# Attention's last projection in four score banks, and products of no use in PE's waits during the norms

## The chip, the cores and the metric

The kernel runs on one core of a Trainium2 chip. The metric is the device time of one execution in microseconds (us). Engines are named as the profile names them: PE (TensorE; PEld its weight loads), DVE (VectorE), ACT (ScalarE), POOL (GpSimd), SP (SyncE, which issues the DMAs).

## The reference, cut to what matters

The input `x` has 4 images of 192 channels and 32x32 positions, in float32. Three blocks follow one another, each added to its input:

```python
x = x + _L0_conv_ref(_gn(x), ...)        # selective scan in four directions, layer norm, gelu
t = _to_tokens(x)                        # 4 x 1024 tokens of 192 channels
t = t + _L1_attn_ref(_ln_t(t), Wqkv, Wproj, bproj, alpha)
t = t + _L1_ffn_ref(_ln_t(t), gate_w, gate_b, w1, b1, w2, b2)   # 4 experts, top 2, hidden 768
```

`_ln_t` subtracts a token's mean over its 192 channels and divides by the square root of its variance plus 1e-5. Attention has 6 heads of 32 channels, and its weights are a relu, not a softmax:

```python
attn = einsum('bhqd,bhkd->bhqk', q, k) * scale
a = relu(attn); a = a / (a.sum(-1, keepdims=True) + 1e-5)
attn = alpha * a + (1.0 - alpha) * attn / N
out = einsum('bhqk,bhkd->bhqd', attn, v)      # then out @ Wproj.T + bproj
```

The second summand is linear in `attn`, so it is computed without the square of scores, as q times (k transposed times v). The kernel calls that part `lin`, the first part `o`, and projects their sum.

## The kernel before, in words

`build` calls five stages, each in a block of its own: the scan (`ssm_phase`), a norm (`norm_phase` named `scan_norm`), attention (`attention_phase`), a second norm (`ffn_norm`) and the experts (`ffn_phase`). Within a block every engine has its own instruction list, in the order in which the code issues it; lists meet only at semaphores, and a stage starts when the engines have ended the one before. Channels lie on partitions: 192 are split into 128 and 64 (`CT`), so nearly every step comes twice, and an image is 1024 columns, two halves of 512. `xy` holds all four images.

**A norm.** Two images form a set `s`. `means(s)` multiplies by a matrix of 1/192, four column groups of 32 side by side (PE, L827); `copy_mean` moves the result out (ACT, L883); `widen` spreads a row over 128 partitions with the constant `spread` (PE, L838); `centre` subtracts (DVE, L961); `squares` (ACT, L892); `variances(s)` multiplies the squares like the means (PE, L854); `invert` takes a logarithm and an exponential (ACT, L899 and L901); the result is widened again, and `scale` multiplies (DVE, L970). The first norm has four sets: sets 0 and 1 normalise the scan's output, which then gets a gelu (ACT, L910) and the residual (DVE, L979; semaphore `added`, eight steps), and sets 2 and 3 normalise that sum for attention. The second norm has two sets, and at its end ACT and POOL split the experts' weights into a high and a low part (L915, L949). PE's order is: means and widening of sets 0 and 1, variances 0, widening, variances 1, widening; then means 2, widening, variances 2, means 3, widening, widening of set 2's deviations, variances 3, widening.

**Attention.** `B * NH` = 24 heads, each with 8 tiles of 128 keys. PE's list goes by steps `g` of two tiles: the scores of the next two tiles into one of two score tensors `pscore` (two banks each, L1159), projection jobs of this or the next image placed at fixed steps (`jobs_at`) in two banks `pj`, then the weighted sums of tiles 2g and 2g+1 into `pav` (L1172). The relu of a tile runs on ACT (L1274), for tiles 1 and 5 of a head on DVE (L1381). A score may overwrite its banks when the relu of the tile two before has run. When a head's 8 tiles are summed, ACT copies `pav` to `raw` (L1280). DVE normalises heads in pairs, in four steps spread over the next pair's relus (`normalise`): add 1e-5 to the denominators (L1393), the reciprocal in two halves of 256 columns (L1398), and the scaling by alpha and the reciprocal into `o` (L1406). Then `o[0] + lin[0]` is added on POOL (L1320) after four heads, and `o[1] + lin[1]` on DVE after all six (`finish_heads`, L1414). The projection is four jobs, channel part by half (L1219), each with two products (128 rows of `o[0]`, 64 rows of `o[1]`) and an addition of the bias and of the stage's input on DVE (L1373). For images 0 to 2 these jobs lie among the next image's heads. For the last image nothing is left to lie among: after the last weighted sums come the last pair's normalisation, the addition, and the four jobs, and SP stores the result (`store_x2`, L1132).

Of the kernel before, what the change touches and what calls it, by code (L numbers as in the profile page):

```python
# [6 lines left out]
ALU = mybir.AluOpType  # L7
# [3 lines left out]
B, C, HH, WW = 4, 192, 32, 32  # L11
L = HH * WW
# [19 lines left out]
DMA = 16  # L32
# [703 lines left out]
def norm_phase(nc, io, xy, name, x1=None, loads=(), splits=()):  # L736
# [5 lines left out]
    with ExitStack() as ctx:  # L742
# [73 lines left out]
        @block.tensor  # L816
        def _(pe):
            pe.wait_ge(ready, 2)

            def means(s):  # L820
                if s >= SETS:
                    pe.wait_ge(added, (s - SETS + 1) * CS)
                if s:
                    pe.wait_ge(mean_copied, s)
                for i, (_, n) in enumerate(CT):
                    for g in range(CS):
                        last = nc.tensor.matmul(pm[32 * g:32 * g + 32, :], mean_w[0:n, :], source(i, s * CS + g),  # L827
                                                start=(i == 0), stop=(i == 1))
                last.then_inc(mean_done, 1)

            def widen(s, src, w_index):
                for j in range(IMG):
                    w = w_index(s * IMG + j)
                    if w >= 3:
                        pe.wait_ge(*wide_used(w - 3))
                    for h in range(2):
                        g = 2 * j + h
                        last = nc.tensor.matmul(wide[w % 3][:, h * HALF:(h + 1) * HALF], spread[32 * g:32 * g + 32, g, :],  # L838
                                                src[32 * g:32 * g + 32, :], start=True, stop=True)
                    last.then_inc(wide_full, 1)  # L840

            def widen_means(s):
                if s == 0:
                    pe.wait_ge(spread_in, DMA)
                pe.wait_ge(mean_copied, s + 1)
                widen(s, mean, wide_mean)

            def variances(s):
                pe.wait_ge(sq_done, (s + 1) * IMG)
                if s:  # L850
                    pe.wait_ge(rstd_done, s)
                for i, (_, n) in enumerate(CT):
                    for g in range(CS):
                        last = nc.tensor.matmul(pv[32 * g:32 * g + 32, :], mean_w[0:n, :], sq[s % n_sq][i][:, g * HALF:(g + 1) * HALF],  # L854
                                                start=(i == 0), stop=(i == 1))
                last.then_inc(var_done, 1)

            def widen_rstds(s):
                pe.wait_ge(rstd_done, s + 1)
                widen(s, rstd, wide_rstd)  # L860

            for s in range(0, rounds * SETS, 2):
                means(s)
                widen_means(s)
                if s == 0:
                    means(s + 1)
                    widen_means(s + 1)
                    variances(s)
                else:
                    variances(s)  # L870
                    means(s + 1)
                    widen_means(s + 1)
                widen_rstds(s)
                variances(s + 1)
                widen_rstds(s + 1)
# [130 lines left out]
def attention_phase(nc, io, xy, x1, x2, w_high, w_low):  # L1006

    with ExitStack() as ctx:
# [6 lines left out]
        def sem(n):  # L1015
# [35 lines left out]
        s_full, relu_act, relu_dve, av_done, raw_done, den_done, rden_done, o_done, o_lin0, o_lin1, x2_stored = (sem(n) for n in (  # L1051
            "s_full", "relu_act", "relu_dve", "av_done", "raw_done", "den_done", "rden_done", "o_done", "o_lin0", "o_lin1",
            "x2_stored"))
        block = ctx.enter_context(nc.Block())


# [2 lines left out]
        def jobs_at(g, slot):  # L1059

            b, m = divmod(g, STEPS)
            out = []
            if slot == 0:
                if 1 <= b <= B and PROJ_AT <= m < PROJ_AT + 4:
                    out.append((b - 1, ("proj", *divmod(m - PROJ_AT, 2))))
                if b < B and KVD_AT <= m < KVD_AT + 2:
                    out.append((b, ("kvd", m - KVD_AT)))
                if b < B and LIN_AT <= m < LIN_AT + 4:
                    out.append((b, ("lin", *divmod(m - LIN_AT, 2))))
                if b + 1 < B and QK_AT <= m < QK_AT + 8:  # L1070
                    out.append((b + 1, QK[m - QK_AT]))
            elif b + 1 < B and KV_AT <= m < KV_AT + KT:
                out.append((b + 1, ("kv", m - KV_AT)))
            return out

        FIRST = [(0, kind) for kind in QK] + [(0, ("kv", t)) for t in range(KT)]
        TAIL = B * STEPS + PROJ_AT
        ORDER = FIRST + [job for g in range(TAIL + 4) for slot in range(2) for job in jobs_at(g, slot)]
        NUMBER = {job: number for number, job in enumerate(ORDER)}

        def full(job):
# [18 lines left out]
        @block.sync  # L1100
        def _(sp):
            for i, (c0, n) in enumerate(CT):
                sp.dma_start(wp[i][:], io["wproj"][c0:c0 + n, :]).then_inc(w_in, DMA)
                sp.dma_start(bp[i][:], io["bproj"][c0:c0 + n, :]).then_inc(w_in, DMA)
                sp.dma_start(lin_c[i][:], io["alpha_c"][c0:c0 + n, :]).then_inc(al_in, DMA)
            sp.dma_start(alpha[:], io["alpha"].to_broadcast([128, NH])).then_inc(al_in, DMA)

            def stack_head(head):

                b, h = divmod(head, NH)  # L1110
                i, r = divmod(h * HD, 128)
                if h * HD % 128 == 0:
                    sp.wait_ge(q_low, b * 4 + i * 2 + 2)
                    for half in range(2):
                        sp.wait_ge(*used((b, ("qk", 1, i, half))))
                if head >= SLOTS:
                    sp.wait_ge(s_full, (head - SLOTS + 1) * KT)
                for j in range(2):
                    for part in range(4):
                        t = (hi, lo)[part % 2 if j == 0 else part // 2]  # L1120
                        sp.dma_start(stack[j][head % SLOTS][part * HD:(part + 1) * HD, :],
                                     t[j][i][r:r + HD, :]).then_inc(stacked[head % SLOTS], DMA)

            def load_x1(b):
                for i, (c0, n) in enumerate(CT):
                    sp.dma_start(xr[i][:], x1[b, c0:c0 + n, :]).then_inc(xr_in, DMA)

            def store_x2(b):
                for half in range(2):
                    sp.wait_ge(*used((b, ("proj", 1, half))))  # L1130
                for i, (c0, n) in enumerate(CT):
                    sp.dma_start(x2[b, c0:c0 + n, :], xy[i][:, bcols(b)]).then_inc(x2_stored, DMA)  # L1132

            for head in range(B * NH):
                stack_head(head)
                b, h = divmod(head, NH)
                if head == SLOTS - 1:
                    load_x1(0)
                elif h == NH - 2 and b:
                    store_x2(b - 1)  # L1140
                    load_x1(b)
            store_x2(B - 1)
            sp.wait_ge(x2_stored, B * 2 * DMA)
# [3 lines left out]
        def _(pe):  # L1147
# [79 lines left out]
            for g in range(B * STEPS):  # L1227
# [6 lines left out]
                weighted(2 * g + 1)  # L1234
                for b, kind in jobs_at(g, 1):
                    job(b, kind)
            for g in range(TAIL, TAIL + 4):
                for b, kind in jobs_at(g, 0):
                    job(b, kind)


        @block.scalar
# [81 lines left out]
        def _(dve):  # L1324
# [61 lines left out]
            def normalise(pair, step):  # L1386
# [12 lines left out]
                else:  # L1399
                    dve.wait_ge(rden_done, (pair + 1) * 2)  # L1400
                    for g, half in PAIR:
# [5 lines left out]
                                                       alpha[q:q + HD, h:h + 1], rden[r:r + HD, :],  # L1407
                                                       ALU.mult, ALU.mult).then_inc(o_done, 1)

            def finish_heads(b):  # L1410
                dve.wait_ge(o_done, (b + 1) * NH * 2)
                for half in range(2):
                    dve.wait_ge(*used((b, ("lin", 1, half))))
                nc.vector.tensor_tensor(o[1][:], o[1][:], lin[1][:], ALU.add).then_inc(o_lin1, 1)  # L1414

            for b, kind in FIRST:
                job(b, kind)
            for g in range(TAIL + 5):
                if g < B * STEPS:
                    relu(2 * g)  # L1420
                    relu(2 * g + 1)
                if g:
                    for slot in range(2):
                        for b, kind in jobs_at(g - 1, slot):
                            job(b, kind)
                if g >= KT:
                    pair, step = divmod(g - KT, KT)
                    if step < 4 and pair < B * NH // 2:
                        normalise(pair, step)
                if g and g % STEPS == 4 and g // STEPS <= B and g >= STEPS:  # L1430
                    finish_heads(g // STEPS - 1)
                if g % STEPS == TOKENS_AT and g // STEPS + 1 < B:
                    tokens(g // STEPS + 1)


E = 4
# [428 lines left out]
```

## Time and profile before

| | us |
|---|---|
| median of 3 runs (2562.6 to 2571.97) | 2565.43 |
| the profiled execution | 2568.91 |
| its span | 2567.1 |

| engine | busy us | share of the span |
|---|---|---|
| PE | 2256.6 | 88% |
| DVE | 1680.9 | 65% |
| POOL | 1288.5 | 50% |
| ACT | 1058.5 | 41% |

The mean granted clock of TensorE over the span is 0.948 of full speed. Busy shares are means over stages that differ: the scan takes the first 1403 us, the first norm 80, attention some 465, the second norm 44.5 and the experts the last 574.

### The profile page before, as it was taken

The page shows a single profiled execution, that of the slowest core. Times are in us where ns is not written, and L with a number is a line of the kernel's source. Part 1 is how long each engine was busy: PE and PEld are TensorE (multiplying, and loading weights), DVE is VectorE, ACT ScalarE, POOL GpSimd, SP SyncE. Part 2 cuts the span into 40 slices and gives each one's busy share as a digit, 9 for nine tenths or more (in the row PEclk, how much of TensorE's full clock was granted, in tenths as well). Part 3 has the DMA queues.
Part 4 walks back from the last instruction along what each step waited for, and adds up shares of the span by engine and source line. Part 5 has one row for each costly group of instructions (what it writes and reads, how often), then busy time and mean ns, then how long its engine had stood idle before and what let it go on. Part 6 is the DMA issues. An engine that isn't in the chain of part 4 may idle for free. (4 is left out here: it accounts for less than half of the span.)

```text
span 2567.1 us, 26838 instructions
## 1 busy us (share of the span) xinstructions
PE 2256.6 (88%) x9522; PEld 984.5 (38%) x9522; DVE 1680.9 (65%) x1276; ACT 1058.5 (41%) x1190; POOL 1288.5 (50%) x546
## 2 busy tenths in 40 slices
PE   7987899887899778997777589999986899999998
PEld 3432243332333223332221145454431455555554
DVE  4799999999999999999997635554553310111111
ACT  3455454445555445544442544454442321111121
POOL 0699999899998999989995000000001200000000
PEclk9999999989999999999999589999995899999999
DMA  3211112221111221111311342322313101010100
GB/s 87 49 44 42 33 42 48 47 56 33 42 35 42 57 51 42 34 41 33 71 37 28 85 97 50 91 56 68 82 42 102 40 25 49 25 49 25 49 25 12
DMA packets 43314, 126.06 MB, mean 49 GB/s; under 512 B 11240, under 2 KB 12200, under 8 KB 42792
## 3 DMA queue, kind: packets, MB, share of 16 engines
q1 hardware_dynamic: 43176, 124.32, 19.7%
q8 instruction: 75, 1.23, 0.2%
q14 instruction: 63, 0.52, 0.1%
HBM read 32.99 MB, written 9.50 MB: 17 GB/s over the span
## 5 line engine op out<-in xcount | busy, mean ns | idle before, releaser
L704 POOL TENSOR_TENSOR hc<-hst,bc 128x1024 f32<-128x1024 f32 x384 | 908.0, 2384 | 107.6 <-DVE hst L641 102.7
L641 DVE TENSOR_TENSOR_SCAN hst<-pda,dbu 128x1024 f32<-128x1024 f32 x384 | 875.5, 2280 | 5.9 <-DVE dbu L632 4.8
L495 ACT ACTIVATE pda<-pda,a_neg 128x1024 f32<-128x1024 f32 x384 | 416.1, 1086 | 432.6 <-PE pda L328 429.3
L632 DVE TENSOR_TENSOR dbu<-pdtu,bc 128x1024 f32<-128x1024 f32 x384 | 462.1, 1203 | 51.7 <-PE pdtu L315 51.2
L328 PE MATMUL pda<-pdt,sel 128*128 128x512 f32 x768 | 291.6, 462 | 112.2 <-DVE hst L641 111.3
L315 PE MATMUL pdtu<-pdu,sel 128*128 128x512 f32 x768 | 309.5, 485 | 61.5 <-DVE dbu L632 58.8
L356 PE MATMUL py<-hc,ssum 128*32 128x256 f32 x3072 | 345.2, 522 | 16.2 <-POOL hc L704 15.6
L1755 DVE SCALAR_TENSOR_TENSOR termA<-pA,b,gA 128x1024 f32<-128x1024 f32 x16 | 20.6, 1285 | 462.7 <-PE pB L1616 451.5
L1662 ACT ACTIVATE hid<-ph,b 128x1024 f32<-128x1024 f32 x96 | 106.9, 1113 | 440.5 <-PE ph L1600 440.5
L328 PEld LDWEIGHTS pda<-pdt,sel 128*128 128x128 f32 x768 | 119.7, 196 | 369.3 <-DVE hst L641 269.3
L302 PE MATMUL pz<-xy,wbc 128*128 (+1 forms) x480 | 221.7, 549 | 7.5 <-ACT bc L463 2.4
L315 PEld LDWEIGHTS pdtu<-pdu,sel 128*128 128x128 f32 x768 | 131.6, 199 | 203.1 <-DVE dbu L632 159.3
L1172 PE MATMUL pav<-a,vx 128*64 128x512 f32 x768 | 193.5, 604 | 0.0
L1274 ACT ACTIVATE a<-pscore 128x1024 f32<-128x1024 f32 x144 | 144.2, 1022 | 107.4 <-PE pscore L1159 106.6
L1613 PE MATMUL pA<-hid,w 128*128 128x512 f32 x384 | 182.2, 597 | 0.5 <-DVE gp L1699 0.5
L1600 PE MATMUL ph<-xh,w1h 128*128 (+1 forms) x380 | 158.7, 418 | 4.0 <-ACT hid L1662 3.6
L1600 PE MATMUL ph<-xh,w1l 128*128 (+1 forms) x380 | 148.8, 392 | 0.0
L1320 POOL TENSOR_TENSOR o<-o,lin 128x1024 f32<-128x1024 f32 x4 | 9.5, 2371 | 253.1 <-DVE o L1406 253.1
L1381 DVE TENSOR_SCALAR a<-pscore 128x1024 f32<-128x1024 f32 x48 | 58.6, 1220 | 116.9 <-PE pscore L1159 116.6
L356 PEld LDWEIGHTS py<-hc,ssum 128*32 128x32 f32 x3072 | 64.9, 110 | 169.0 <-issue 125.1
L302 PEld LDWEIGHTS pz<-xy,wbc 128*128 128x128 f32 x480 | 79.9, 196 | 102.8 <-issue 77.1
L1159 PE MATMUL pscore<-stack 128*128 128x512 f32 x384 | 112.7, 414 | 1.3 <-ACT a L1274 1.3
(224 smaller groups left out, 2440.1 us busy)
## 6 DMA issues: line engine op xcount, KB each, us to landing
pdt<-tH SPq DMA_DIRECT2D x48, 256.0 KB, 3.7
pdt<-tL SPq DMA_DIRECT2D x48, 256.0 KB, 4.3
pdu<-spW SPq DMA_DIRECT2D x48, 256.0 KB, 3.8
pdu<-spL SPq DMA_DIRECT2D x48, 256.0 KB, 4.3
stack<-hi SPq DMA_DIRECT2D x64, 128.0 KB, 2.4
stack<-lo SPq DMA_DIRECT2D x64, 128.0 KB, 2.4
gA<-gates_scratch SPq DMA_DIRECT2D x16, 512.0 KB, 4.2
udup<-xy SPq DMA_DIRECT2D x24, 256.0 KB, 4.7
```

The lines of the kernel that those rows point to most:

```text
L302: mm = nc.tensor.matmul(out, wbc[i][:, k, j, :, :], x_cols(i, b + nb, k, 2 * half + q), start=(i == 0), stop=(i == 1))
L315: last = nc.tensor.matmul(pdtu[:, half * HALF:(half + 1) * HALF], sel[:, 2 * s + cg, :].bitcast(F32R), pdu[pair][:, ki, half * HALF:(half ...
L328: last = nc.tensor.matmul(pda[u % 2][:, half * HALF:(half + 1) * HALF], sel[:, 2 * s + cg, :].bitcast(F32R), pdt[pair][:, ki, half * HALF: ...
L356: last = nc.tensor.matmul(py[32 * g:32 * g + 32, q * (HALF // 2):(q + 1) * (HALF // 2)], ssum[:, s, :], v, start=False, stop=(q == 1 and p ...
L495: nc.scalar.activation(pda[u % 2][:], pda[u % 2][:], ACT.Exp, scale=a_neg[:, g:g + 1]).then_inc(decay_done, 1)
L632: nc.vector.tensor_tensor(dbu[u % 3][:], pdtu[:], bc[:, k, 0, :], ALU.mult).then_inc(dbu_done, 1)
L641: nc.vector.tensor_tensor_scan(o(hst[u % NH_ST]), o(pda[u % 2]), o(dbu[u % 3]), 0.0, ALU.mult, ALU.add).then_inc(scan_done, 1)
L704: nc.gpsimd.tensor_tensor(hc[u % N_HC][:], hst[u % NH_ST][:], bc[:, k, 1, :], ALU.mult).then_inc(hc_done, 1)
L1172: last = nc.tensor.matmul(pav[head % 2][half * 64:half * 64 + 64, :], vx[b % 2][:, t, h, :], a[n % 4][:, half * HALF:(half + 1) * HALF], s ...
L1274: nc.scalar.activation(a[n % 4][:], pscore[n % 2][:], ACT.Relu).then_inc(relu_act, 1)
L1600: last = nc.tensor.matmul(ph[:, half * HALF:(half + 1) * HALF], w[:, e, t * 128:(t + 1) * 128].bitcast(F32R), x[:, bass.ds(b * L + half * ...
L1613: nc.tensor.matmul(pA[e % 2][:, half * HALF:(half + 1) * HALF], w2[:, e, t, 0:128], hid[n % 3][:, half * HALF:(half + 1) * HALF], start=(t ...
```

## The change

In attention the last image's projection leaves the jobs and becomes a function of its own at the end of PE's list. The four results are held open in the four banks of the score tensors; first come the four products with `o[0]` and the four with `lin[1]`, then, after a wait for the last head's scaling, the four with `o[1]`. So `o[1] + lin[1]` is no longer added on DVE for the last image. The last pair of heads is normalised head by head: the first at step 93, between the relus, the second at the end. The additions of bias and input read the score banks, and SP waits for them.

In the norms PE gets products whose results nobody reads: a 128x128 by 128x512 float32 product of the constant `spread` with itself, into the bank that the next means or variances overwrite. Each waits for a semaphore of the chain.

```diff
+            def fill(bank, signal, count, times=1):
+                pe.wait_ge(signal, count)
+                for _ in range(times):
+                    nc.tensor.matmul(bank[:], spread[:, 0, :], spread[:].rearrange("p g c -> p (g c)"), start=True, stop=True)
             def means(s):
+                if s == 2:
+                    fill(pm, norm_done, 2)
+                    fill(pm, norm_done, 3, 2)
+                    fill(pm, norm_done, 4, 2)
+                    fill(pm, gelu_done, 2)
+                    for n in range(1, CS):
+                        fill(pm, added, n)
                 if s >= SETS:
                     pe.wait_ge(added, (s - SETS + 1) * CS)
...
             def widen_means(s):
+                if s == 1:
+                    fill(pv, cen_done, 1)
+                    fill(pv, sq_done, 1)
                 pe.wait_ge(mean_copied, s + 1)
                 widen(s, mean, wide_mean)
             def variances(s):
+                if s >= SETS:
+                    pe.wait_ge(rstd_done, s)
+                    fill(pv, cen_done, s * IMG + 1)
+                    fill(pv, sq_done, s * IMG + 1)
                 pe.wait_ge(sq_done, (s + 1) * IMG)
...
-                if 1 <= b <= B and PROJ_AT <= m < PROJ_AT + 4:
+                if 1 <= b < B and PROJ_AT <= m < PROJ_AT + 4:
...
             def store_x2(b):
-                for half in range(2):
-                    sp.wait_ge(*used((b, ("proj", 1, half))))
+                if b == B - 1:
+                    sp.wait_ge(last_added, 4)
+                else:
+                    for half in range(2):
+                        sp.wait_ge(*used((b, ("proj", 1, half))))
...
-            for g in range(TAIL, TAIL + 4):
-                for b, kind in jobs_at(g, 0):
-                    job(b, kind)
+            def last_projection():
+                pe.wait_ge(o_lin0, B)
+                for half in range(2):
+                    pe.wait_ge(*used((B - 1, ("lin", 1, half))))
+                for x, part, first, last in ((0, o[0], True, False), (1, lin[1], False, False), (1, o[1], False, True)):
+                    if last:
+                        pe.wait_ge(o_done, B * NH * 2)
+                    for i, (c0, m) in enumerate(CT):
+                        for half in range(2):
+                            mm = nc.tensor.matmul(pscore[i][0:m, half * HALF:(half + 1) * HALF], wp[x][:, c0:c0 + m],
+                                                  part[:, half * HALF:(half + 1) * HALF], start=first, stop=last)
+                            if last:
+                                mm.then_inc(last_full, 1)
+            last_projection()
...
+            def normalise_one(g):
+                pair = LAST_PAIR
+                dve.wait_ge(raw_done, pair * 2 + g + 1)
+                for half in range(2):
...
+                    nc.vector.tensor_scalar(den[r:r + HD, :], raw[g][q + HD:q + 2 * HD, :], 1e-5, None,
+                                            ALU.add).then_inc(den_done, 1)
+                dve.wait_ge(den_done, pair * 4 + 2 * (g + 1))
+                r = 2 * g * HD
+                nc.vector.reciprocal(rden[r:r + 2 * HD, :], den[r:r + 2 * HD, :]).then_inc(rden_done, 1)
+                dve.wait_ge(rden_done, pair * 2 + g + 1)
...
+                for half in range(2):
...
+                    nc.vector.scalar_tensor_tensor(o[i][c:c + HD, half * HALF:(half + 1) * HALF], raw[g][q:q + HD, :],
+                                                   alpha[q:q + HD, h:h + 1], rden[r:r + HD, :],
+                                                   ALU.mult, ALU.mult).then_inc(o_done, 1)
+            def last_residual():
+                dve.wait_ge(xr_in, B * 2 * DMA)
+                for i, (_, m) in enumerate(CT):
+                    for half in range(2):
+                        dve.wait_ge(last_full, 2 * i + half + 1)
+                        cols = slice((B - 1) * L + half * HALF, (B - 1) * L + (half + 1) * HALF)
+                        nc.vector.scalar_tensor_tensor(xy[i][:, cols], pscore[i][0:m, half * HALF:(half + 1) * HALF], bp[i][:],
+                                                       xr[i][:, half * HALF:(half + 1) * HALF], ALU.add, ALU.add).then_inc(last_added, 1)
...
-            for g in range(TAIL + 5):
+            for g in range(B * STEPS + 1):
...
-                    if step < 4 and pair < B * NH // 2:
+                    if step < 4 and pair < LAST_PAIR:
                         normalise(pair, step)
-                if g and g % STEPS == 4 and g // STEPS <= B and g >= STEPS:
+                if g == B * STEPS - KT // 2 + 1:
+                    normalise_one(0)
+                if g and g % STEPS == 4 and g >= STEPS:
                     finish_heads(g // STEPS - 1)
...
+            normalise_one(1)
+            last_residual()
```

## Rows read from the trace of the kernel before

**Rows 1.** Sums by stage, two norms: stretch, length, busy by engine, PE clock, DMA.
```profile
1403.00:1483.00 80.00, 46.91 (x192) 7.82 (x192) 45.95 (x42) 37.78 (x42) 4.99 (x2) 0.52 0.33 90
...
1948.50:1993.00 44.50, 23.41 (x96) 3.70 (x96) 18.52 (x18) 17.98 (x17) 13.29 (x2) 0.50 0.42 130
```

**Rows 2.** Timeline, attention's end: start us, us, engine, line, operation, idle before, releaser.
```profile
1917.61 0.60 ACT L1280 ACTIVATE raw<-pav 128x512 f32<-128x512 f32 x1 [2.12 <-PE pav L1172]
1918.24 1.77 DVE L1393 TENSOR_SCALAR den<-raw 32x512 f32<-32x512 f32 x4 [5.99 <-ACT raw L1280]
1920.05 3.36 DVE L1398 RECIPROCAL rden<-den 128x256 f32<-128x256 f32 x2
1923.45 3.06 DVE L1406 SCALAR_TENSOR_TENSOR o<-raw,alpha,rden 32x512 f32<-32x512 f32 x4
1926.54 1.22 DVE L1414 TENSOR_TENSOR o<-o,lin 64x1024 f32<-64x1024 f32 x1
...
1927.90 15.64 PE L1219 MATMUL pj<-o,wp 128*128 128x512 f32 x16 [10.34 <-DVE o L1414]
...
1943.58 0.74 DVE L1373 SCALAR_TENSOR_TENSOR xy<-pj,bp,x1r 64x512 f32<-64x512 f32 x1 [3.05 <-PE pj L1219]
...
1948.66 1.28 ACT L917 ACT_TABLE_LOAD   x1 [30.45 <-PEq L1008]
```

**Rows 3.** PE by stretch: stretch, length, busy (records), granted clock, DMA share, GB/s.
```profile
1426.00:1428.00 2.00, 2.00 (x16) 0.65 0.00 0
...
1430.00:1432.00 2.00, 0.79 (x8) 0.71 0.00 0
...
1920.00:1922.00 2.00, 0.00 (x0) 1.00 0.00 0
1922.00:1924.00 2.00, 0.00 (x0) 0.59 0.00 0
...
1928.00:1944.00 16.00, 15.54 (x16) 0.50 0.00 0
...
2014.00:2016.00 2.00, 2.00 (x7) 0.87 0.00 0
```

**Rows 4.** Timeline of PE, experts: the same product form at either clock.
```profile
2011.49 3.46 PE L1613 MATMUL pA<-hid,w 128*128 128x512 f32 x4 [0.46 <-DVE gp L1699]
...
2018.75 1.88 PE L1613 MATMUL pA<-hid,w 128*128 128x512 f32 x4
```

**Rows 5.** Timeline, the last two heads of attention.
```profile
1905.13 2.37 POOL L1320 TENSOR_TENSOR o<-o,lin 128x1024 f32<-128x1024 f32 x1 [92.15 <-DVE o L1406]
...
1906.92 0.60 ACT L1280 ACTIVATE raw<-pav 128x512 f32<-128x512 f32 x1 [1.32 <-PE pav L1172]
...
1911.03 1.22 DVE L1381 TENSOR_SCALAR a<-pscore 128x1024 f32<-128x1024 f32 x1 [4.73 <-PE pscore L1159]
...
1912.79 1.20 PE L1159 MATMUL pscore<-stack 128*128 128x512 f32 x4
...
1913.91 3.65 PE L1172 MATMUL pav<-a,vx 128*64 128x512 f32 x16
```

**Rows 6.** Groups by line, first norm, DVE: one operation on 128 and on 64 partitions.
```profile
L961 DVE TENSOR_TENSOR xy<-xy,scan_norm_wide 128x1024 f32<-128x1024 f32 x4 | 4.9, 1213 | 9.3 <-PE scan_norm_wide L838 9.3
...
L961 DVE TENSOR_TENSOR xy<-xy,scan_norm_wide 64x1024 f32<-64x1024 f32 x4 | 4.8, 1206 | 0.0
```

**Rows 7.** Timeline of the norms.
```profile
1415.18 2.09 PE L838 MATMUL scan_norm_wide<-scan_norm_mean,scan_norm_spread 32*128 32x512 f32 x8 [1.21 <-ACT scan_norm_mean L883]
...
1429.65 1.14 PE L838 MATMUL scan_norm_wide<-scan_norm_rstd,scan_norm_spread 32*128 32x512 f32 x8 [1.48 <-ACT scan_norm_rstd L901]
...
1435.36 9.16 DVE L979 TENSOR_TENSOR scan_norm_x<-xy,scan_norm_x 128x1024 f32<-128x1024 f32 x8
...
1440.03 3.80 PE L827 MATMUL scan_norm_pm<-scan_norm_x,scan_norm_mean_w 128*32 128x512 f32 x16 [9.24 <-DVE scan_norm_x L979]
...
1979.61 13.29 POOL L949 TENSOR_TENSOR w1l<-w,w1h 128x3072 fp32r<-128x3072 f32 x2 [72.11 <-ACT w1h L915]
```

More of the change, by code:

```diff
@@ L1053, in attention_phase @@
             "x2_stored"))
+        last_full, last_added = sem("last_full"), sem("last_added")
         block = ctx.enter_context(nc.Block())
@@ L1076, in attention_phase @@
         FIRST = [(0, kind) for kind in QK] + [(0, ("kv", t)) for t in range(KT)]
-        TAIL = B * STEPS + PROJ_AT
-        ORDER = FIRST + [job for g in range(TAIL + 4) for slot in range(2) for job in jobs_at(g, slot)]
+        LAST_PAIR = B * NH // 2 - 1
+        ORDER = FIRST + [job for g in range(B * STEPS) for slot in range(2) for job in jobs_at(g, slot)]
         NUMBER = {job: number for number, job in enumerate(ORDER)}
@@ L1408, in normalise @@
                                                        ALU.mult, ALU.mult).then_inc(o_done, 1)
+            def normalise_one(g):
+                pair = LAST_PAIR
+                dve.wait_ge(raw_done, pair * 2 + g + 1)
+                for half in range(2):
+                    q = half * 2 * HD
+                    r = (2 * g + half) * HD
+                    nc.vector.tensor_scalar(den[r:r + HD, :], raw[g][q + HD:q + 2 * HD, :], 1e-5, None,
[4 more added lines that the diff above has]
+                dve.wait_ge(rden_done, pair * 2 + g + 1)
+                h = 2 * (pair % (NH // 2)) + g
+                i, c = divmod(h * HD, 128)
+                for half in range(2):
+                    q = half * 2 * HD
+                    r = (2 * g + half) * HD
+                    nc.vector.scalar_tensor_tensor(o[i][c:c + HD, half * HALF:(half + 1) * HALF], raw[g][q:q + HD, :],
[9 more added lines that the diff above has]
+                                                       xr[i][:, half * HALF:(half + 1) * HALF], ALU.add, ALU.add).then_inc(last_added, 1)
             def finish_heads(b):
```

## The prediction

> **What bounds the kernel now.** I read the page first (PE busy 88% of the span, one core), then the chain of waits: it reaches back only to 1993 us, where the experts' stage begins, so it says nothing of the stages before. They are separate blocks, and a stage starts when the one before has ended; so I took sums by stage, the granted clock in short stretches, and the timeline where PE stands idle. The two norms take 80 and 44.5 us at a mean clock of 0.52 and 0.50, which is the lower of TensorE's two levels, 1.2 of 2.4 GHz, nearly throughout [rows 1]. At the end of attention the timeline shows a plain chain: the last weighted product has ended, ACT copies it out, DVE adds 1e-5 (1.77), inverts (3.36), scales (3.06), adds `lin` (1.22), and only then PE projects: idle 10.34, then 16 records in 15.64 us; the last residual ends at 1944.32, and the next stage's first instruction stands at 1948.66 [rows 2]. In that pause PE's clock went from full to half (full at 1920 to 1922, 0.59 in the next two us) and stayed at half for the whole projection [rows 3]. What becomes shorter here, or in a norm, comes off the end one for one.
>
> **The change, part by part.** All sums are made in the trace of the profiled execution (2568.9 us, of which 2567.1 span); it is 3.5 us above the median of the runs, 2565.4, and the difference is then taken from the median.
>
> *A product's price.* A 128x512 f32 product is two records on PE. Four records took 1.88 us at full clock and 3.46 at half [rows 4]; without the 0.16 by which the last outlasts the next one's start, a product is 0.86 at full and 1.73 at half.
>
> *The early head.* `normalise_one(0)` comes on DVE behind ACT's copy that ends at 1907.52 [rows 5]. It is half of the pair's small steps and one reciprocal over 64 partitions and 512 columns. No such row exists. If time goes by columns it is 3.36, like the two of 256; if by partitions, 1.7. A 64x1024 operation takes 1206 ns and a 128x1024 one 1213 [rows 6], so I take columns: 0.89 + 3.36 + 1.53 and 0.1 for the hand-overs = 5.9 us, until 1913.4. In DVE's queue the relu of tile 189 stands behind it; it ran at 1911.03 [rows 5], so it comes 2.4 us later and ends at 1914.7. `score(191)` waits for that relu, and behind it in PE's queue stand all the last weighted products. Of the two scores in the row at 1912.79 (1.20 us), the second began half a microsecond later, near 1913.3; now it begins at 1914.7. So the last weighted product ends 1.4 us later, at 1919.0 instead of 1917.56. Bounds: 0 (reciprocal by partitions: the relu is ready near 1913) to 2.4. The cover is the slack that PE has in front of that score; nothing else hides it.
>
> *The last head.* The copy ends at 1919.7, and DVE needs 5.9 again: 1925.6. Before, from copy to first projection it was 9.7 (1918.21 to 1927.90) [rows 2]: the other head's half and the addition of `lin` (1.22) are gone.
>
> *PE meanwhile.* Eight products need only `o[0]` and `lin[1]`. POOL finished `o[0]` at 1907.50 [rows 5] and the banks are free once the last relus have been weighted, so PE starts at 1919.0 with no pause: 8 x 0.86 = 6.9, until 1925.9. DVE is ready at 1925.6, so PE itself is late next. The four products with `o[1]` take 3.4, until 1929.3. DVE's additions (0.74 each) follow product by product; the last ends near 1930.1. Before: 1944.3. That is **-14.2**: 12.2 from the projection (3.4 for 15.64), 3.5 from what stands between the copy and its dependent part (6.2 for 9.7), 1.4 given back at the relu.
> The clock is the doubtful term. Full held for some 5 us after the last product of before [rows 3], and now PE has no such pause. If it falls before the last four, they take 6.9: end at 1933.6, -10.7. If all twelve ran at half: 20.8 from 1919.0, end at 1940.6, -3.7. I take full, as nearest to the row at 1920 to 1922.
> The new wait on SP (`last_added`) stands where two waits on the projection stood, with the same two stores behind it and nothing else; cost nothing. ACT and POOL do the same as before.
>
> *Two products ahead of the second widening, in both norms.* PE was idle 1.21 us there [rows 7]. Two products at half are 3.5, so that widening, and with it centring and variances, comes 2.2 later; at full 1.7, so 0.5 later. In return PE now has no pause from the first widening through the variances. I expect the clock to rise in there: in this trace it rose near 1427.5, in a stretch where PE was busy throughout [rows 3]. At full the variances take 1.9 less (half of 3.80), a widening 0.95 less (2.09 against 1.14 [rows 7]). Between +2.2 (no rise) and -2.4 (rise at the start) I take -0.5 for each norm, the rise in mid-stretch. The first norm's chain carries it on to attention, the second's to the weights' split on POOL, which ends the stage [rows 7].
>
> *Nine products ahead of the third means.* They wait for norms, gelus and additions, and the means for the last of eight additions, which ended at 1440.0 after 9.16 us [rows 7]. The first can run at 1430.8, behind the last widening; the next two wait for the third norm, two operations of 1.15 us before the additions begin, so 1433.1. From there PE has no pause at half clock: 8 x 1.73, until 1446.9, +6.9. At full they wait for the norms and are over at 1440.6, +0.6. If the clock rises behind two of them, as it did behind the four records at 2011.49 (3.46 us; 0.87 at 2014 to 2016 [rows 3, 4]), two are paid at half and six at full: until 1441.7, +1.7. Means and widening at full then return 1.9 + 0.95: -1.15 for this part. Bounds -2.3 to +6.9.
>
> *Four products in the later variances.* Each pair is tied to centred and squared tiles that come ahead of what the variances wait for; late by 0 to 1.73 per pair. If the clock holds, means, widenings and variances of the last two sets give 7.5 back (three groups at 1.9, two at 0.95); if it falls again, as it did by 1431 after one pause of 1.48 us [rows 3, 7], nothing. I take +0.85: half clock again, and one pair late by half a product.
>
> Norms: -0.5 - 0.5 - 1.15 + 0.85 = **-1.3**. With -14.2 it is **-15.5**: 2553.4 on the profiled scale, **2549.9** on the median's.
>
> **A row and a rule.** Sixteen records of the projection kept PE busy for 15.64 us without a pause, and the clock stood at half before, during and after them [rows 2, 3]; near 1427.5 another such stretch did lift it [rows 3]. The Trainium skill, "TensorE: Matmul & The Clock Gate", section on the clock gate, says that the default state is throttled and that activity releases the throttle. By that rule alone the added products would bring full clock and hold it, and the time would be that of the first rival; by the row they may bring nothing, which is the third.
>
> **Rivals.**
> *The clock holds through the norms.* For it: products now sit in most pauses. Against: one pause of 1.48 us was enough for a fall. It gives the 7.5 above and saves the 0.85: -15.5 - 8.35 = -23.9, 2541.5.
> *The gain at the tail is cut.* The last four at half (-10.7), or a longer delay at the relu (+1), and norms in which the products cost what they bring (0): -10 to -11, 2555. For it: the projection's records of 64 rows did not lift the clock in 15.64 us [rows 2], and eight of the twelve are of that kind. That is within 0.5%.
> *The useless products stand in the way.* One mechanism: PE takes its queue in order, and if the clock does not answer, each is 1.73 in front of a useful one. 2.2 twice, 6.9, and 1.73 in one of the later pairs: +13.0 in the norms. It decides where the tail brings less than that: with the tail's twelve also at half, -3.7, the sum is +9.3, 2574.7; with the relu at its bound (+1.0) and the other pair late as well it is +12.0. With the tail at full it is -1.2. For it: both norms stood at half for all but some 3 us. Against: the trace's clock rose in the densest of their stretches [rows 3].
> *No useful overlap* (the eight early products held by something else): PE would start at 1925.6 with 12 at half and end at 1947.2: +2.9, against which stands that every operand was there at 1907.5 [rows 5].
>
> **How the numbers follow.** 0.5%, about what a measurement of this kernel tells from no change, is 12.8 us. Forecast 0.61, nine tenths of it beyond 12.8; clock holds 0.16; tail cut 0.15; the last two together 0.08, of which 0.03 slower by over 0.5%. Faster 0.55 + 0.16 = 0.71, slower 0.03, same 0.26. The forecast's own range is 2546 to 2554; to hold 8 in 10 it reaches down to the first rival and up over the second: 2541 to 2559.
>
> **What would show it.** Right: in the tail PE without a pause after the last weighted product, twelve products in about 10.3 us, the granted clock 1.0 until 1929, the next stage's first instruction 14 us earlier; the relu of tile 189 near 1913.4 and `score(191)` waiting for DVE; in the norms a clock above 0.6 on average. Wrong: records of the projection at over 0.8 us each; means(3rd) later by more than 2 us at half clock; a reciprocal of 64 partitions at 1.7 us; a stage that starts with a wait that is not there now.

## The result, and the profile after

The changed kernel takes 2549.07 us (median of 4 runs, 2545.46 to 2551.32) against 2566.35 for the kernel before (4 runs), so the medians differ by 17.3 us. The ratio estimated from these runs is 0.9922, 95% interval 0.9904 to 0.994; it is not the quotient of the two medians (0.9933), and taken by itself it says 20 us less (15 to 25). The forecast was 2549.9. The two profiled executions differ by 18.9 us of span. From the first DMA issue or first instruction of each stage in both traces:

| stage | before, us | after, us | difference | forecast |
|---|---|---|---|---|
| scan | 1403.3 | 1405.1 | +1.8 | 0 |
| first norm | 79.4 | 70.8 | -8.6 | -0.8 |
| attention | 466.0 | 452.6 | -13.4 | -14.2 |
| second norm | 44.6 | 44.2 | -0.4 | -0.5 |
| experts | 573.9 | 575.5 | +1.6 | 0 |

The first and last rows are the same code in both kernels; the scan alone took 1399.7 to 1407.5 us over all the executions profiled below. So a stage's length in a trace says more about a part than the total does. The total came out where it was forecast although one term was far too small.

Sums by stage of the kernel after, the columns as in [rows 1]:

```profile
1405.00:1475.90 70.90, 50.66 (x222) 12.26 (x222) 45.94 (x42) 37.51 (x41) 5.00 (x2) 0.80 0.37 101
...
1928.40:1972.60 44.20, 23.30 (x100) 4.37 (x100) 18.51 (x18) 17.98 (x17) 13.29 (x2) 0.58 0.44 131
```

The granted clock of the first norm is 0.80 where it was 0.52. PE is busy longer (50.66 for 46.91) and the stage is shorter.

The end of attention in the timeline after, beside [rows 2, 5]:

```profile
1900.06 0.60 ACT L1318 ACTIVATE raw<-pav 128x512 f32<-128x512 f32 x1 [1.32 <-PE pav L1196]
...
1901.60 3.35 DVE L1459 RECIPROCAL rden<-den 64x512 f32<-64x512 f32 x1
...
1906.52 1.22 DVE L1419 TENSOR_SCALAR a<-pscore 128x1024 f32<-128x1024 f32 x1
...
1907.80 0.73 PE L1183 MATMUL pscore<-stack 128*128 128x512 f32 x2 [1.14 <-DVE a L1419]
...
1912.05 3.85 PE L1272 MATMUL pscore<-o,wp 128*128 128x512 f32 x8
1912.17 0.60 ACT L1318 ACTIVATE raw<-pav 128x512 f32<-128x512 f32 x1 [2.57 <-PE pav L1196]
...
1915.82 3.84 PE L1272 MATMUL pscore<-lin,wp 64*128 64x512 f32 x8
...
1917.09 1.52 DVE L1466 SCALAR_TENSOR_TENSOR o<-raw,alpha,rden 32x512 f32<-32x512 f32 x2
...
1919.59 3.84 PE L1272 MATMUL pscore<-o,wp 64*128 64x512 f32 x8
...
1922.61 1.60 DVE L1477 SCALAR_TENSOR_TENSOR xy<-pscore,bp,x1r 64x512 f32<-64x512 f32 x2 [0.25 <-PE pscore L1272]
```

PE goes from the weighted sums straight into three groups of four products (eight records each), without a pause. DVE has the last head's scaling ready at 1918.61, and PE comes to the products that need it at 1919.59. From the last copy's start to the last residual's end it is 12.0 us; before it was 26.7 (1917.61 to 1944.32). The relu at 1906.52 shows the price of the early head: the score behind it waits for DVE, which it did not before.

PE's granted clock over those twelve products:

```profile
1912.00:1924.00 12.00, 11.43 (x26) 1.00 0.00 0
```

The first norm after, PE's timeline (the products of no use are L824):

```profile
1433.17 9.21 PE L824 MATMUL scan_norm_pm<-scan_norm_spread 128*128 128x512 f32 x16 [0.41 <-DVE xy L990]
1442.32 2.06 PE L840 MATMUL scan_norm_pm<-scan_norm_x,scan_norm_mean_w 128*32 128x512 f32 x16
1445.10 1.14 PE L851 MATMUL scan_norm_wide<-scan_norm_mean,scan_norm_spread 32*128 32x512 f32 x8 [0.72 <-ACT scan_norm_mean L903]
1448.76 4.08 PE L824 MATMUL scan_norm_pv<-scan_norm_spread 128*128 128x512 f32 x4 [2.52 <-DVE xy L981]
1452.97 2.77 PE L874 MATMUL scan_norm_pv<-scan_norm_sq,scan_norm_mean_w 128*32 128x512 f32 x16
1455.67 2.06 PE L840 MATMUL scan_norm_pm<-scan_norm_x,scan_norm_mean_w 128*32 128x512 f32 x16
...
1466.32 2.06 PE L874 MATMUL scan_norm_pv<-scan_norm_sq,scan_norm_mean_w 128*32 128x512 f32 x16 [1.08 <-ACT scan_norm_sq L912]
...
1469.85 1.14 PE L851 MATMUL scan_norm_wide<-scan_norm_rstd,scan_norm_spread 32*128 32x512 f32 x8 [1.47 <-ACT scan_norm_rstd L921]
```

Means that took 3.80 at half clock [rows 7] take 2.06, and so do the last variances. The row at 1448.76 is the one to look at: two useless products at half clock, 4.08 us, and they end just before the variances at 1452.97, whose operands ACT has only then. They delay nothing, and within the variances the clock rises:

```profile
1453.00:1455.00 2.00, 2.00 (x12) 0.63 0.00 0
1455.00:1457.00 2.00, 2.00 (x20) 1.00 0.00 0
```

### The profile page after: what moved, and what is told of

It is laid out like the page before. It is cut to its first block and busy times, and to the rows that moved or that the text cites. A ratio compares the mean times of both kernels' runs of the same rounds, so it can differ in the third digit from the quotient of the medians.

```text
span 2548.2 us, 26915 instructions
## 1 busy us (share of the span) xinstructions
PE 2256.8 (89%) x9564; PEld 991.4 (39%) x9564; DVE 1682.3 (66%) x1275; ACT 1058.7 (42%) x1190; POOL 1288.3 (51%) x546
## 5 line engine op out<-in xcount | busy, mean ns | idle before, releaser
L356 PEld LDWEIGHTS py<-hc,ssum 128*32 128x32 f32 x3072 | 65.1, 111 | 170.3 <-issue 125.2
```

The source lines that it names most:

```text
L356: last = nc.tensor.matmul(py[32 * g:32 * g + 32, q * (HALF // 2):(q + 1) * (HALF // 2)], ssum[:, s, :], v, start=False, stop=(q == 1 and p ...
```

## The experiments

Each was timed against the kernel before on its own chip; intervals are at 95%. Where a gain is given beside a ratio, it goes by the ratio. Stage lengths are read from each run's trace, one execution of each kernel.

### One part at a time

The tail without the products of no use, and the products with the tail of before:

```diff
 tail_only: the changed kernel, without
-                if s == 2:
-                    fill(pm, norm_done, 2)
...
-                if s == 1:
-                    fill(pv, cen_done, 1)
-                    fill(pv, sq_done, 1)
...
-                if s >= SETS:
-                    pe.wait_ge(rstd_done, s)
-                    fill(pv, cen_done, s * IMG + 1)
-                    fill(pv, sq_done, s * IMG + 1)
 products_only: the kernel before, with those lines
```

> Leaves out all products of no use in the norms; the tail of attention as changed. Theory (the parts add, and the norms' share is what the trace after showed): the tail alone brings 13.3 us, the time is 13 below before (ratio 0.995), the first norm takes 79 to 80 us again and the second 44.2 to 44.6, the last twelve products take 11.3 us. Rival (the norms' gain in the trace after was the luck of one execution, and they bring 1.3 as predicted): the tail brings the rest of the measured 17.3, so 16 below before, and the stretch from the last head's copy to the last residual is over 14 us shorter.

> The kernel before with the products of no use in both norms, the tail of attention as before. Theory: the first norm takes 70 to 75 us instead of 79.4, the second 43 to 44.5 instead of 44.6, the time is 4 to 9 below before (ratio 0.9965 to 0.998). Rival (the clock holds only by luck, on the mean 1.3 gained): first norm 76 to 80 us, time within 2 us of before. Third theory (the products mostly stand in the way): up to 4 slower.

Measured: tail alone 2554.93 us (11 runs), ratio 0.9954 (0.994 to 0.9969), 12 us less; from the last copy to the last residual 12.0 us as in the changed kernel, first norm 79.8, second 44.5. Products alone 2560.3 us (12 runs), ratio 0.9975 (0.9961 to 0.9988), 6 us less; first norm 73.1, second 42.7. So the parts add up within their intervals, both intervals exclude no change, and about two thirds of the gain are the tail's. The norms' share was not the luck of one execution: the rival of the first run (16 less from the tail alone) lies just outside its interval, which ends at 15.4, and the first norm without the products is back at 79.8. The sign in the trace that this rival named, over 14 us less from the last copy to the last residual, does not tell the two apart: it is 14.7 here and in the changed kernel, and the whole of attention is 13.1 shorter, as the last copy comes later. The rival of the second run (within 2) lies outside its interval too, which begins at 3.

### The early head one step later

```diff
-                if g == B * STEPS - KT // 2 + 1:
+                if g == B * STEPS - KT // 2 + 2:
                     normalise_one(0)
```

> The changed kernel with the early head's normalisation one step later on DVE, behind the relu of tile 189 instead of ahead of it. Theory (the relu's delay is on the path, and DVE is ready before PE has done its eight products either way): the last head's copy starts 1.3 us earlier counted from attention's start (435.0 instead of 436.3), DVE is ready less than 1 us before PE, and the last residual ends 1.3 us earlier; time 1 to 1.5 below the changed kernel. Rival (the delay is hidden, or the later head holds up the last one on DVE by more than PE's slack): no change or up to 1 us slower.

Timeline of that kernel, the same stretch:

```profile
1896.66 0.60 ACT L1318 ACTIVATE raw<-pav 128x512 f32<-128x512 f32 x1 [1.32 <-PE pav L1196]
...
1900.77 1.22 DVE L1419 TENSOR_SCALAR a<-pscore 128x1024 f32<-128x1024 f32 x1 [4.73 <-PE pscore L1183]
...
1902.53 1.19 PE L1183 MATMUL pscore<-stack 128*128 128x512 f32 x4
...
1907.36 0.60 ACT L1318 ACTIVATE raw<-pav 128x512 f32<-128x512 f32 x1 [2.13 <-PE pav L1196]
1907.98 0.87 DVE L1455 TENSOR_SCALAR den<-raw 32x512 f32<-32x512 f32 x2 [0.17 <-ACT raw L1318]
```

Both scores stand in one row again. From the copy of head 22 to that of head 23 it is 10.70 us, in the changed kernel 12.11, before 10.69: the early head cost 1.4 us and this takes it back. DVE is free 0.17 us before the last copy ends, and nothing is late behind. Counted from attention's start the copy came at 435.9 and not 435.0: attention up to head 22 took 1.1 us longer in this execution than in that of the changed kernel, so that measure misled and the distance between copies decides. Time: 2544.26 us (6 runs), ratio 0.9919 (0.9904 to 0.9934), which by itself can't be told from the changed kernel's.

### What the early start is worth, and what lifts the clock there

```diff
 wait_first: the changed kernel
             def last_projection():
+                pe.wait_ge(o_done, B * NH * 2)
                 pe.wait_ge(o_lin0, B)
 wait_first_by_bank: the same, and
-                for x, part, first, last in ((0, o[0], True, False), (1, lin[1], False, False), (1, o[1], False, True)):
-                    for i, (c0, m) in enumerate(CT):
-                        for half in range(2):
+                for i, (c0, m) in enumerate(CT):
+                    for half in range(2):
+                        for x, part, first, last in ((0, o[0], True, False), (1, lin[1], False, False), (1, o[1], False, True)):
```

> The changed kernel with the wait for the last head's scaling ahead of all twelve products instead of ahead of the last four: the same work in the same order, no early start. Theory A (the early start is worth the eight products' time at full clock and keeps the clock): PE idles 6.6 us in front, the clock falls to half within the twelve, which take 17 to 21 us instead of 11.3, and the last residual ends 12 to 17 us later than in the changed kernel. Theory B (the clock does not matter here, only the overlap): the twelve take 11.3 us at full clock and the last residual ends 6.7 us later.

> The twelve products all behind the wait for the last head, as in the run with the wait first, but ordered bank by bank: o[0] (128 rows), lin[1] and o[1] (64 rows each) for one bank, then the next, so that products of 128 and of 64 rows alternate as in the projection of before. Theory (the order of operands decides whether the clock rises: four products of 128 rows in a row lifted it, alternating ones left it at half for 15.6 us): the granted clock stays at 0.5 from the first product to the last, the twelve take 21.5 to 23 us instead of 13.4, the last residual ends 8 to 10 us later than with the wait first. Rival (it rises in any dense stream, and before it was chance): 13 to 15 us.

PE's timeline with the wait first, then its clock in the first and in the other products:

```profile
1919.85 5.90 PE L1273 MATMUL pscore<-o,wp 128*128 128x512 f32 x8 [6.54 <-DVE o L1467]
1925.68 3.84 PE L1273 MATMUL pscore<-lin,wp 64*128 64x512 f32 x8
1929.45 3.84 PE L1273 MATMUL pscore<-o,wp 64*128 64x512 f32 x8
```

```profile
1919.80:1925.70 5.90, 5.85 (x9) 0.63 0.00 0
1925.60:1933.00 7.40, 7.40 (x17) 1.00 0.00 0
```

and ordered bank by bank, its first rows and its clock:

```profile
1921.81 2.07 PE L1271 MATMUL pscore<-o,wp 128*128 128x512 f32 x2 [6.54 <-DVE o L1465]
1923.81 2.07 PE L1271 MATMUL pscore<-lin,wp 64*128 64x512 f32 x2
1925.68 3.92 PE L1271 MATMUL pscore<-o,wp 64*128 64x512 f32 x4
```

```profile
1921.80:1944.30 22.50, 22.49 (x24) 0.50 0.00 0
```

With the wait first: 2553.75 us (4 runs), ratio 0.9948 (0.9931 to 0.9965). From the last copy to the last residual it is 20.7 us, 8.7 later than in the changed kernel. Neither theory holds as it was stated: the pause of 6.54 us did cost the clock (A), but the first four products, of 128 rows, brought it back, so the twelve took 13.4 and not 17 to 21. Ordered bank by bank the same twelve took 22.5 us at half clock from first to last, and the last residual came 9.1 us later than with the wait first, as expected. The one run took 2570.8 us, within the spread of the kernel before (2558.9 to 2573.8, 11 runs), so the time says no more than that.

PE was busy throughout in both, so density alone does not decide. Two traces more stand on the side of the order: in the kernel before and in the products alone the tail alternates as well, and both stood at 0.50 over 15.64 us. The order changes two things, though, the rows of successive products and how often they add into one bank, and no run changes one alone. At the start of attention in the kernel before, products of 128 rows add six times into one bank, and the clock did rise there, so the rows are the likelier of the two:

```profile
1490.00:1492.00 2.00, 2.00 (x6) 0.50 0.00 0
1492.00:1494.00 2.00, 2.00 (x8) 0.93 0.00 0
```

Those are another form of product, one record each, and the wait first was traced once. So that the rows are the cause is likely and not shown.

### Which products bring the norms' gain, and by what

```diff
 second_widening_only: the changed kernel, without the nine and the four
 later_sets_only: the changed kernel, without the two ahead of the second widening
 small_products: the changed kernel, with
-                    nc.tensor.matmul(bank[:], spread[:, 0, :], spread[:].rearrange("p g c -> p (g c)"), start=True, stop=True)
+                    nc.tensor.matmul(bank[:, 0:16], spread[:, 0, :], spread[:, 0, 0:16], start=True, stop=True)
```

> The changed kernel with the two products ahead of the second widening alone, none in the third means and the later variances. Theory (the gain of the first norm lies in its later sets, which the nine and four products keep at full clock): the first norm takes 78 to 80 us, as without products, the second 42.7 to 44.2; time 13 below before. Rival (the early products start it and the clock then holds by itself): first norm 75 or less.

> The changed kernel without the two products ahead of the second widening, with the nine and the four in the later sets. Theory: the first norm takes 70 to 72 us, that is 8 below the 79.4 and 79.8 without any, the second 44.5; time 20 below before. Rival (the nine only pay for themselves, as predicted: -0.3): first norm 78 to 79.5.

> The changed kernel with every product of no use cut from 512 columns to 16, at the same places behind the same waits. Theory (what they bring is the granted clock, and PE's work is what lifts it): the first norm takes 79 to 80 us at a mean clock of 0.5 to 0.55 and the second 44.5, as with none; time 13 below before. Rival (the waits themselves help, by keeping PE's queue further on): first norm 71 to 75 us, second under 44.

| run | time, us | ratio (interval) | first norm, us | its clock | from its second means on, us | second norm, us |
|---|---|---|---|---|---|---|
| tail alone | 2554.93 | 0.9954 (0.994 to 0.9969) | 79.8 | 0.52 | 72.9 | 44.5 |
| two only | 2557.75 | 0.9958 (0.994 to 0.9976) | 76.3 | 0.63 | 72.1 | 42.7 |
| nine and four only | 2547.93 | 0.9937 (0.9913 to 0.996) | 72.1 | 0.74 | 65.2 | 44.5 |
| all, 16 columns | 2556.83 | 0.9952 (0.9936 to 0.9968) | 81.1 | 0.52 | 74.2 | 43.3 |
| all | 2549.07 | 0.9922 (0.9904 to 0.994) | 70.8 | 0.80 | 65.1 | 44.2 |

The intervals of the times overlap, so the traces have to tell these kernels apart, and they need one correction. The clock at the very start of the stage differs between executions. The first means, ahead of every product of no use, with the tail alone and with the two only:

```profile
1402.91 3.79 PE L833 MATMUL scan_norm_pm<-xy,scan_norm_mean_w 128*32 128x512 f32 x16 [1.78 <-DVE scan_norm_eps L960]
```

```profile
1402.10 2.06 PE L833 MATMUL scan_norm_pm<-xy,scan_norm_mean_w 128*32 128x512 f32 x16 [1.76 <-DVE scan_norm_eps L963]
```

So with the two only, the second means begin 2.7 us sooner after the stage's start, and the products have no part in that. The column "from its second means on", from the start of the second set's means to the end of the stage, leaves it out; for the kernel before it is 72.5.

The last row but one is the control: the same waits with hardly any work behind them, and the first norm is 1.3 us longer than with none, its clock 0.52 in both. Its sums of PE, beside those of the tail alone:

```profile
1405.50:1486.60 81.10, 55.53 (x222) 0.52 0.32 89
```

```profile
1402.70:1482.50 79.80, 47.27 (x192) 0.52 0.31 90
```

So what the products bring is the clock, and it takes their work. The later sets carry nearly all of it, as expected: from the second means on, the nine and four alone take 7.7 us off, all together 7.8, and the two early ones alone 0.8. The 76.3 of that run, which neither expectation had (78 to 80, or 75 and less), is the stage's start. No run keeps the four without the nine.

The second norm of the control, 43.3 instead of 44.5, was not expected; the means of its second set ran in 2.66 us, part of them at full clock, so the clock rose there without the products' work in this execution. In the changed kernel the same means, which stand ahead of the products there too, took 3.80 us in one trace and 2.66 in the other, and the second norm 44.2 and 42.7. So at one place of one list the clock can rise in one execution and not in the next, and like beside like the two products bring 0.3 (44.2 for 44.5) or 0.6 (42.7 for 43.3).

### More products, and the later head

```diff
 more_products: the kernel with the later head, and
             def variances(s):
...
+                elif s and n_sq == 1:
+                    fill(pv, rstd_done, s)
+                    fill(pv, sq_done, s * IMG + 1)
...
             def widen_rstds(s):
+                if s != 2:
+                    fill(pm, mean_copied, s + 1)
```

> The changed kernel with the early head one step later on DVE and with more products of no use: one behind each variances (but the third set's) ahead of the widening of its deviations, in both norms, and two ahead of the second norm's second variances. Theory (a pause there lets the clock fall, and the products keep it): the second norm's last variances take 2.0 us instead of 3.8 and its last widening 1.1 instead of 2.1, the stage 41 to 41.5 us instead of 44.2; first norm 69 to 71; with the 1.4 of the later head the time is 4 below the changed kernel, 21 below before (ratio 0.992). Rival (they arrive late and stand in front): second norm 44.2 to 46, first up to 2 more, time no better than the changed kernel.

> The changed kernel once more, on the chip of the next run. Theory (the clock's part in the norms is no luck): first norm 69.5 to 73 us, second 42.7 to 44.2; time 17 below before. Rival: first norm 76 or more.

> The kernel with the later head and more products of no use once more, beside the changed kernel on the same chip. Theory: 4 to 5 us below it (1.4 from the later head, 2 to 3 from the second norm); second norm 41 us. Rival: within 2 us of it.

The end of the second norm, PE's timeline of the changed kernel and of this one:

```profile
1951.12 3.80 PE L874 MATMUL ffn_norm_pv<-ffn_norm_sq,ffn_norm_mean_w 128*32 128x512 f32 x16 [2.65 <-ACT ffn_norm_sq L912]
...
1956.39 2.09 PE L851 MATMUL ffn_norm_wide<-ffn_norm_rstd,ffn_norm_spread 32*128 32x512 f32 x8 [1.47 <-ACT ffn_norm_rstd L921]
```

```profile
1942.96 1.99 PE L824 MATMUL ffn_norm_pv<-ffn_norm_spread 128*128 128x512 f32 x4
...
1945.67 2.06 PE L877 MATMUL ffn_norm_pv<-ffn_norm_sq,ffn_norm_mean_w 128*32 128x512 f32 x16 [0.73 <-ACT ffn_norm_sq L917]
1947.66 1.12 PE L824 MATMUL ffn_norm_pm<-ffn_norm_spread 128*128 128x512 f32 x2
...
1949.20 1.14 PE L851 MATMUL ffn_norm_wide<-ffn_norm_rstd,ffn_norm_spread 32*128 32x512 f32 x8 [0.41 <-ACT ffn_norm_rstd L926]
```

The pauses in front (2.65 and 1.47 us) are filled, and variances and widening stand at full clock. The second norm takes 40.9 us in both runs. Time 2540.69 us (6 runs), ratio 0.9902 (0.988 to 0.9925), and again 2539.52 (4 runs), 0.9896 (0.9875 to 0.9916); the changed kernel beside the second of these 2547.26 (6 runs), 0.9926 (0.9907 to 0.9944). It is the best version found, 7.7 us below the changed kernel by those medians (the two intervals overlap), of which the traces explain 1.4 by the head and 1.7 to 3.3 by the second norm (42.7 and 44.2 in the changed kernel's two traces). The first norm is no shorter (71.4 and 71.6 for 70.8 and 70.4), though both its traces began at half clock; from the second means on it takes 64.5 and 64.7 for 65.1 and 66.2. The scan, the same code in both, was 7 us shorter in this trace than in the changed kernel's beside it, so the rest is not shown to be the change's. The changed kernel's first norm, again 70.4, is the sixth full set of products between 69.5 and 73.6, against 79.4 and 79.8 with none; from the second means on these are 65.1 to 69.3, against 72.5 and 72.9.

## Why the prediction was right, and where not

- **A product's price** (0.86 and 1.73) held: two useless products at half took 4.08 with the wait between them, the twelve 11.4 us. That is 1.1 over the 10.3 forecast. Within four products of a kind the pitch was as priced; each group of four takes 3.77 from start to start, 0.33 more than 4 x 0.86, where the operand's rows or columns change. It more than accounts for the 0.8 between -14.2 and -13.4.
- **The reciprocal goes by columns**: 64 partitions by 512 columns took 3.35 us, forecast 3.36.
- **The relu's delay**: forecast 2.4 on DVE and 1.4 on the last weighted product; measured 1.42 between the copies, and all of it came back when the head was put behind the relu.
- **PE is late next, not DVE**: forecast by 0.3 us, measured 0.98 (1918.61 to 1919.59).
- **The clock held over the twelve**, the term named as the doubtful one. The run with the wait first shows what it hung on, the missing pause: 6.54 us of it and the clock was at half. The bound "all twelve at half, 20.8" was not reached there: 13.4 in groups, and 22.5 when ordered bank by bank.
- **The two early products**: -0.5 forecast for each norm. In the second norm it was right in this trace (-0.4): 3.67 us of products at half, the widening 2.3 later, then widening and variances at full, and back to half. In other executions it was -1.9, of which the control has 1.2 without the products' work. In the first norm the deviations' second widening ended 1.85 us earlier after the stage's start, of which some 1.2 are the very first means, which here still ran at full clock (2.62 us for 3.79) and owe nothing to the change; so some 0.7 is left for the two.
- **The nine**: the means began 2.4 late (forecast 1.7; the clock rose behind more of the nine), and means and widening returned 2.7 of it (forecast 2.85). I also misread what they wait for: it is the fourth of the eight additions that ends at 1440.0, the 9.16 us are all eight; the time used was the right one.
- **The failed step is the four products in the later variances.** I took it that the clock, once fallen, stays down, and priced them at +0.85. Measured: the clock did fall, at 1447.6, and then rose behind the very products I had counted as a cost, while PE would have waited for ACT anyway [the rows at 1448.76 and 1453.00]. With the tail alone, where they are missing, the same variances and the means behind them ran without a pause from 1453.12 to 1460.65 at half clock (3.79 and 3.80). The later sets returned 9.1 us from the third means to the end of the stage (42.7 before from its start at 1440.0, 33.6 after) and not the 2.9 - 0.85 = 2.0 of the sum: 2.7 by the third means and their widening, 6.4 by what follows. The premise that one pause of 1.48 us is enough for a fall did not hold everywhere either: the last widening of the stage came after a pause of 1.47 and took 1.14, at full clock [the row at 1469.85]. So the first rival's gain came about in the first norm, though not by its mechanism: the clock did not hold, it was lifted again in time. That the four and not the nine ahead of them did it is read from the trace alone. Of the rule set against the row, the Trainium skill's "TensorE: Matmul & The Clock Gate", section on the clock gate (activity releases the throttle): the norms agree, 0.52 to 0.80; the bank-by-bank run does not, 22.5 us of products at 0.50.
- **The total** was met at the forecast's value by luck, because two errors and the noise of the same code ran against each other: the tail brought 0.8 less, the norms 7.7 more (1.2 of it the start of the first norm at full clock), and the scan and the experts were 3.4 longer in this pair of executions; and the profiled execution of before lay further above its median (2.6) than that of after (0.9). The interval on the ratio (15 to 25 us less) has the forecast's 15.5 at its near end.
- The rival of useless products in the way fell: in no trace did they cost more than they brought, except with 16 columns (+1.3 in the first norm). The rival without overlap fell with the first trace.

## What to carry to other kernels

At the end of a stage, list which operands of the last step are ready before the chain is, open an accumulation for each output bank there is room for, and put the ready products first: it hides their work and leaves PE no pause. A product of no use that ends before the signal PE would wait for cost nothing here even at half clock, so price such fillers by where they end, not by their duration. Before a stage's length is put down to a change, look at the rows ahead of the first changed instruction: here they alone differed by 2.7 us between executions. Look at what a moved step is put in front of on its new engine: one position later the early head cost nothing.

## What the runs showed of the hardware

- The same twelve float32 products, PE busy without a pause in both, took 13.4 us when the four of 128 rows came first (clock 0.63, then 1.00) and 22.5 when products of 128 and 64 rows alternated, bank by bank (0.50 throughout); one execution each. The projection of before, 15.64 us at half, was of the second kind.
- A pause of 6.54 us ended the full clock; with PE's list without a pause it stood at 1.00 for the twelve products in every trace of the changed tail.
- The scan's end, the same code in all kernels, lay between 1399.7 and 1407.5 us over the traces: more than most of the effects in this document.
